# First loads of an eight-core transformer kernel held back by SyncE; query weights and transposed context cut into pieces

### What is the reference?

```python
def _L0_xattn_ref(x, media, media_mask, ln_q_g, ln_q_b, Wq, Wkv, Wo, attn_gate, ln_ff_g, ln_ff_b, W1, W2, ff_gate):
    scale = DIM_HEAD ** (-0.5)                  # HEADS = 16, DIM_HEAD = 64, DIM = 256
    qn = layernorm(x, ln_q_g, ln_q_b)
    q = qn @ Wq * scale
    kv = media @ Wkv                            # media: 1444 rows of 128
    k, v = jnp.split(kv, 2, axis=-1)
    q, k, v = (split_heads(q), split_heads(k), split_heads(v))
    sim = jnp.einsum('bhid,bhjd->bhij', q, k)
    sim = jnp.where(media_mask[:, None, None, :], sim, neg_inf)
    attn = jax.nn.softmax(sim, axis=-1)
    out = jnp.einsum('bhij,bhjd->bhid', attn, v)
    out = out.transpose(0, 2, 1, 3).reshape(x.shape[0], x.shape[1], INNER)
    x = x + jnp.tanh(attn_gate) * (out @ Wo)
    h = layernorm(x, ln_ff_g, ln_ff_b)
    h = jax.nn.gelu(h @ W1, approximate=False) @ W2
    return x + jnp.tanh(ff_gate) * h
# layer 1: rms norm, causal self-attention with rotary positions, 16-head
#          attention to the same context, gated expert feed-forward
# layers 2 and 3: attention to a projected memory, gate, rms norm
```

### What does the change do?

SyncE loads `wq` in two halves (output columns 0 to 511 and 512 to 1023) and the transposed context in the three column pieces, each on its own semaphore. It now waits between loads: for x before it issues `wk0`, for the first half of `wq` before the context pieces, for the second half before the mask, and for `wk0` before the context in rows. TensorE waits for one half of `wq` at a time, ScalarE for one piece of the context at a time. The five loads of `wo`, `w1`, `w2` and the two `qkv` share one semaphore (`mid`), and the gates share `wv0`'s.

```diff
--- before.py
+++ after.py
@@ -239,7 +239,7 @@
 
 
         load = {n: sem(f"load_{n}") for n in [
-            "x", "consts", "pos", "ctxT", "wq", "wk0", "gates", "mask", "ctx", "wv0", "wo", "w12", "qkv", "rot", "d1", "l1att", "kst0", "kst1", "kst2", "kst3",
+            "x", "consts", "pos", "ctxT0", "ctxT1", "ctxT2", "wq0", "wq1", "wk0", "mask", "ctx", "wv0", "mid", "rot", "d1", "l1att", "kst0", "kst1", "kst2", "kst3",
             "mem", "gu", "down"]}
         consts = sem("consts")
         mean_mm, centred, squared, var_mm = sem("mean_mm"), sem("centred"), sem("squared"), sem("var_mm")
@@ -339,12 +339,19 @@
                 sp.dma_start(dst, src).then_inc(load[s], 16)
 
             ld(x[:, :, :], ins["xT"], "x")
+            half = F0 // 2
+            ld(wq[:, :, 0:half], ins["wq"][:, :, 0:half], "wq0")
             ld(vec[:, :], ins["vec"], "consts")
-            ld(wq, ins["wq"], "wq")
+            ld(wq[:, :, half:F0], ins["wq"][:, :, half:F0], "wq1")
+            sp.wait_ge(load["x"], 16)
             ld(wk0, ins["wk0"], "wk0")
-            ld(rawT[:, :], ins["ctxT"], "ctxT")
+            sp.wait_ge(load["wq0"], 16)
+            for j, (k0, k1) in enumerate(PIECES):
+                ld(rawT[:, k0:k1], ins["ctxT"][:, k0:k1], f"ctxT{j}")
+            sp.wait_ge(load["wq1"], 16)
             ld(mask_u8, ins["mask"].partition_broadcast(P), "mask")
             ld(ident[:, :], ins["ident"], "mask")
+            sp.wait_ge(load["wk0"], 16)
             ld(rawn[:, 0:FULL, :], ins["ctx"][0:FULL * P, :].rearrange("(c p) d -> p c d", p=P), "ctx")
             ld(rawn[0:TAIL, FULL:CHUNKS, :], ins["ctx"][FULL * P:SK, :].rearrange("(c p) d -> p c d", p=TAIL), "ctx")
             ld(postab, ins["postab"], "pos")
@@ -352,13 +359,13 @@
             ld(tt_i, ins["tt"].partition_broadcast(P), "pos")
             ld(hmask8[:, :], ins["hmask8"], "pos")
             ld(hmask4[:, :], ins["hmask4"], "pos")
-            ld(tgate[:, :], ins["gates"].partition_broadcast(P), "gates")
+            ld(tgate[:, :], ins["gates"].partition_broadcast(P), "wv0")
             ld(wv0, ins["wv0"], "wv0")
-            ld(wo, ins["wo"], "wo")
-            ld(w1, ins["w1"], "w12")
-            ld(w2, ins["w2"], "w12")
+            ld(wo, ins["wo"], "mid")
+            ld(w1, ins["w1"], "mid")
+            ld(w2, ins["w2"], "mid")
             for e in range(2):
-                ld(wqkv[:, e, :, :], ins["qkv"][e], "qkv")
+                ld(wqkv[:, e, :, :], ins["qkv"][e], "mid")
             for e in range(2):
                 ld(wdn1[:, e, :, :], ins["dense1"][e], "d1")
             ld(wck[:, :], ins["wck"], "l1att")
@@ -481,8 +488,9 @@
             var(0)
             start_clock(EARLY[2])
             pe.wait_ge(norm_ok, 2)
-            pe.wait_ge(load["wq"], 16)
             for m in range(M0):
+                if m % 4 == 0:
+                    pe.wait_ge(load[f"wq{m // 4}"], 16)
                 last = dense(ps[:, 2 + m // 4, (m % 4) * S:(m % 4 + 1) * S],
                              [(wq[:, c, m * P:(m + 1) * P], xn[:, c, :]) for c in range(C)])
                 if m % 4 == 3:
@@ -588,7 +596,7 @@
                     if k == len(UNITS0) - 1 and s < NP:
                         k_piece(s)
                     if k == len(UNITS0) - 1 and s == C0_STEP:
-                        pe.wait_ge(load["wv0"], 16)
+                        pe.wait_ge(load["wv0"], 32)
                         pe.wait_ge(a["o_ev"], k)
                         pe.wait_ge(k_fin, NP)
                         c0_heads(range(8)).then_inc(a["c_mm"], 1)
@@ -601,7 +609,7 @@
                                          start=p_ == 0, stop=p_ == M0 - 1)
                 return last
 
-            pe.wait_ge(load["wo"], 16)
+            pe.wait_ge(load["mid"], 16 * 5)
             pe.wait_ge(gfold, C + 1)
             pe.wait_ge(a["c_ev"], 2)
             o0_rows(0, 4)
@@ -616,7 +624,7 @@
                 last = pe.matmul(ps[:, 0, 0:S], wo_mean[:, p_:p_ + 1].to_broadcast([P, P]), big8[:, p_, :],
                                  start=p_ == 0, stop=p_ == M0 - 1)
             last.then_inc(mean_mm, 1)
-            pe.wait_ge(load["w12"], 32)
+            pe.wait_ge(load["mid"], 16 * 5)
             for c in range(C):
                 pe.wait_ge(norm_ok, 2 + c + 1)
                 for m in range(M0):
@@ -639,7 +647,7 @@
 
             var(2)
             pe.wait_ge(xe_l, 1)
-            pe.wait_ge(load["qkv"], 32)
+            pe.wait_ge(load["mid"], 16 * 5)
             for m in range(4):
                 if m == 2:
                     pe.wait_ge(cv_ok, 1)
@@ -1047,13 +1055,13 @@
                    .then_inc(ev["q0"], 1)
             def t0_hi(j):
                 k0, k1 = PIECES[j]
+                act.wait_ge(load[f"ctxT{j}"], 16)
                 act.activation(thi[:, k0:k1], rawT[:, k0:k1], ACT.Copy).then_inc(a["t_hi"], 1)
 
             def q0_hi(xq):
                 act.wait_ge(a["q_mm"], xq + 1)
                 act.activation(qhi[:, 4 * S * xq:4 * S * (xq + 1)], ps[:, 4 + xq, 0:4 * S], ACT.Copy).then_inc(a["q_hi"], 1)
 
-            act.wait_ge(load["ctxT"], 16)
             t0_hi(0)
             q0_hi(0)
             t0_hi(1)
@@ -1110,13 +1118,13 @@
                         rb0_out(k)
                     if k == len(UNITS0) - 2 and s < M0:
                         if s == 0:
-                            act.wait_ge(load["wo"], 16)
+                            act.wait_ge(load["mid"], 16 * 5)
                         wait(act, wo_sums, s - 2)
                         act.activation(unused[:, s % 3, :], wo[:, s, :], ACT.Copy, scale=1.0 / D, accum_out=wo_mean[:, s:s + 1])\
                            .then_inc(wo_sums, 1)
                     if k == 0 and s == CHUNKS - 1:
                         table(TANH)
-                        act.wait_ge(load["gates"], 16)
+                        act.wait_ge(load["wv0"], 32)
                         act.activation(tgate[:, :], tgate[:, :], ACT.Tanh).then_inc(gates_ok, 1)
                     if k == 1 and s == 0:
                         table(LN_EXP)
```

### What did one profiled run look like?

How to read it: one execution, slowest core, us unless ns; L and a number is a source line. 1 busy time by engine, 2 the same in 40 slices (tenths; PEclk the granted TensorE clock), 3 DMA queues, 4 the chain that set the end, 5 groups by cost and what they waited for, 6 DMA issues and landing times.

```text
span 220.8 us, 4207 instructions; the slowest of 8 cores (219.9 to 220.8 us)
## 1 busy us (share of the span) xinstructions
PE 207.9 (94%) x1621; PEld 169.2 (77%) x1621; DVE 126.3 (57%) x329; ACT 117.4 (53%) x264; POOL 30.8 (14%) x46
## 2 busy tenths in 40 slices
PE   6999899999999999999999999899999799999891
PEld 5997788879978968899987687577777557858491
DVE  0159986668669748413027829897871503165563
ACT  2167766787649955505444921077688233054643
POOL 3006910020000420085000006600000000000000
PEclk9999999999999999999999999999999999999996
DMA  4993899940000000012443442993000000000000
GB/s 81 300 239 41 342 345 323 296 174 0 3 0 0 0 0 3 0 46 39 70 73 67 69 70 52 301 312 129 3 0 3 4 0 0 4 0 0 0 3 19
DMA packets 9238, 18.82 MB, mean 85 GB/s; under 512 B 1946, under 2 KB 6530, under 8 KB 8706
## 3 DMA queue, kind: packets, MB, share of 16 engines
q1 hardware_dynamic: 9218, 18.55, 30.5%
HBM read 16.22 MB, written 0.10 MB: 74 GB/s over the span
## 4 chain that ended last, share of the span: by engine, by line
PE 73%; DVE 16%; ACT 6%; issue 2%; DMA 1%; DVEq 0%; ACTq 0%
PE ps L539 11%; PE ps L514 7%; PE ps L523 7%; PE ps L445 6%; DVE negmin L1469 5%; PE ps L792 5%; PE ps L862 4%; PE ps L806 4%; DVE wide L1336 3%; PE ps L879 2%; PE ps L758 2%; PE ps L943 2%; PE ps L475 2%; PE ps L922 2%; PE ps L623 2%
## 5 line engine op out<-in xcount | busy, mean ns | idle before, releaser
L539 PE MATMUL ps<-pt,split 128*128 128x384 f32 (+5 forms) x144 | 35.8, 362 | 0.8 <-DVE pt L1357 0.8
L1080 ACT ACTIVATE pt<-ps 128x384 fp32r<-128x384 f32 (+5 forms) x48 | 23.6, 501 | 19.5 <-PE ps L523 19.5
L1357 DVE TENSOR_TENSOR pt<-ps,pt 128x384 fp32r<-128x384 f32 (+5 forms) x48 | 27.1, 569 | 11.7 <-ACT pt L1080 11.4
L514 PE MATMUL ps<-split,qr 128*128 128x512 f32 (+3 forms) x117 | 31.5, 398 | 0.2 <-DVE negmin L1336 0.2
L1188 ACT ACTIVATE wide<-ps 128x400 f32<-128x400 f32 (+1 forms) x48 | 20.9, 504 | 15.0 <-PE ps L792 15.0
L1336 DVE CUSTOM_DVE_ANT_0 wide<-ps,bias 128x512 f32<-128x512 f32 (+3 forms) x39 | 24.7, 654 | 5.3 <-PE ps L514 5.2
L539 PEld LDWEIGHTS ps<-pt,split 128*128 128x128 f32 (+1 forms) x144 | 23.9, 189 | 4.6 <-DVE pt L1357 2.4
L523 PE MATMUL ps<-ident,wide 128*128 128x128 f32 (+1 forms) x156 | 25.0, 273 | 0.6 <-ACT wide L1073 0.6
L1469 DVE TENSOR_REDUCE negmin<-ps 128x1 f32<-128x512 f32 (+1 forms) x39 | 23.1, 649 | 3.8 <-PE ps L758 3.2
L523 PEld LDWEIGHTS ps<-ident,wide 128*128 128x128 f32 (+1 forms) x156 | 19.3, 137 | 5.2 <-issue 1.4
L514 PEld LDWEIGHTS ps<-split,qr 128*128 128x128 f32 (+1 forms) x117 | 19.8, 185 | 3.1 <-issue 0.6
(11 more groups left out here) (234 smaller groups left out, 326.7 us busy)
## 6 DMA issues: line engine op xcount, KB each, us to landing
early<-in_gu SPq DMA_DIRECT2D x4, 688.0 KB, 8.6
early<-in_w SPq DMA_DIRECT2D x2, 1024.0 KB, 13.2
wqkv<-in_qkv SPq DMA_DIRECT2D x2, 768.0 KB, 15.8
split<-bias SPq DMA_DIRECT2D x32, 45.1 KB
early<-in_down SPq DMA_DIRECT2D x2, 640.0 KB, 11.2
early<-in_wq SPq DMA_DIRECT2D x1, 1024.0 KB, 7.7
early<-in_wo SPq DMA_DIRECT2D x1, 1024.0 KB, 10.7
wgate<-in_wgate SPq DMA_DIRECT2D x2, 512.0 KB, 11.5
```

The costliest lines, as they stand in the source:

```text
L514: last = pe.matmul(dst, w[:, col:col + m], v[:, k0:k1], start=i == 0, stop=i == 2)
L539: last = pe.matmul(ps[:, 6, 0:w], lh[0:kr, c, :], rh[0:kr, tt % RING, 0:w], start=c == 0 and i == 0, stop=c == CHUNKS - 1 and i == 2)
L1080: act.activation(pthi[0:kr, tt % RING, 0:w], ps[0:kr, 3 + tt % RING, 0:w], ACT.Copy).then_inc(a["pt_hi"], 1)
L1357: dve.tensor_tensor(ptlo[0:kr, tt % RING, 0:w], ps[0:kr, 3 + tt % RING, 0:w], pthi[0:kr, tt % RING, 0:w].bitcast(FP32), ALU.subtract).then ...
```

### What were the times without the change?

| what | value |
|---|---|
| median of 3 runs | 223.65 us (222.69 to 225.88) |
| profiled execution, its own time | 222.55 us |
| span of its slowest core (core 5) | 220.8 us |
| spans of the 8 cores | 219.9 to 220.8 us |
| granted TensorE clock, mean of each core | 0.991 to 0.998 |
| TensorE matmul busy | 207.9 us, 94% |
| VectorE, ScalarE, GpSimd busy | 126.3, 117.4, 30.8 us |
| data moved in the first 60 us | 11.81 MB of the 18.82 MB in all |
| transfer of x, wq, wk0, transposed context: issue to landing | 2.7, 7.7, 9.0, 10.8 us |

### What happened to the run time?

Run time stayed within half a per cent, up by 0.3%.

The changed kernel takes 223.53 us (median of 20 runs, 222.61 and up), the kernel before 222.77 us over 20 runs. The ratio is 1.003, with a 95% interval of 1.0017 to 1.0044: about 0.7 us slower, clear of noise, well inside 2%. Ratios leave out runs in which one die was disturbed, as in the one of 245.51 us here, so a median and a ratio can differ a little.

What follows compares the result with a forecast made beforehand. The prediction took the slowest core's span as the bound, its path in the first 16 us running through filler matmuls. Its sum was 223.65 - 0.4 = about 223.2 us, range 221.6 to 224.9.

Steps and rivals of the forecast that it cites:

- bringing the query weights earlier gives the slowest core about 0 us: First 16 us, core 5: filler matmuls, not a load, set the start of the query matmuls at 9.68 us; gain about 0.
- the list of what moves: Loads behind the waits, said to move the other way: context in rows issued later, merged semaphores first waited for late.
- no longer share bandwidth with those in front: Held-back loads in SyncE's queue: the context in rows should land no later than now, with about 9 us left.
- keeps its length: Core 5, slowest of eight spans from 219.9 to 220.8 us, stays; the slowest falls by 0 to 0.9, taken as 0.4.
- The waits for query weights and context on cores 7 and 2: Before the change core 7 idles 1.3 us for query weights, core 2 0.7 for transposed context; these should go.
- about 9 us of slack: Context in rows reaches GpSimd at 18.59 us, first product at 29.85; the first quarter needs 1.98, leaving about 9.
- The merged semaphores: Shared load semaphores: first waited for in the third group of heads, long after the loads have landed.
- the other side: Four SyncE waits delay later loads 8 to 10 us, first products 3 us late: 226.7 us; over 2% slower 0.02.

### Why was the prediction wrong?

**The main cause.** The change took 223.53 us against 222.77 (ratio 1.003, 1.0017 to 1.0044) because SyncE's holds (its waits between loads) and the new place of the norm weights in the queue make loads late that nobody had to wait for long, on some cores and not on others, and the time is that of the slowest core. With holds and order taken back and the cut into halves and pieces kept, the kernel measured 0.9981 of the kernel before (0.9962 to 1.0000). Each of the two alone, put on those halves and pieces, makes it slower than before (each ratio to the kernel before on the same chip): the holds 1.0077 and, on another chip, 1.0087; the late norm weights 1.0057. The moved line alone, in the kernel before, 1.0050. The change has both and costs less than either: 1.003, and 1.0018 (0.9991 to 1.0045) when measured again on another chip.

**That bringing the query weights earlier gives the slowest core about 0 us** was right for the core that was slowest in the profile. Its path ran through 18 filler matmuls up to the query matmuls at 9.68 us, and the cut of the query weights, measured with no holds, is worth 0 to 0.4% together with that of the context.

**The step that failed first: the list of what moves.** The prediction named the loads behind the waits, and said nothing of the 16 KB of norm weights (so their cost stood at 0 in its sum), though the diff puts their load behind the first half of the query weights. They had landed 1.8 to 2.7 us after issue; behind 512 KB they took 4.3 to 6.7, and VectorE stood 2.2 to 3.9 us until they came on five cores, 2.1 us of that on core 1 for them alone. On that core, the slowest after the change, TensorE started the query matmuls at 9.69 us in place of the 8.86 of the same core before. The Trainium skill, "DMA: Bandwidth & Descriptors", section "Two DMAs through the same engine are not ordered", says that within one queue of one engine descriptors start in order; the trace agrees, since on that core the norm weights, issued 0.7 us behind that half, were used at 8.59 us, 0.3 after it had landed.

**The step that failed second: loads behind a hold "no longer share bandwidth with those in front" and so land no later than before.** They land later. The context in rows, of which this was said, reached GpSimd at 20.0 us in the mean of the eight cores, and at 18.8 before; that cost nothing. The identity did cost: on core 1 it landed at 13.8 us before (issued at 3.94, 9.9 us on its way) and at 17.3 after (issued at 10.28, 7.0 us). The transfer got shorter by 2.9 us and the issue later by 6.3. ScalarE waits for it before it makes the mask's bias only because identity and mask share a semaphore. Not all of this delay is the holds': with the halves and pieces alone SyncE issued the identity at 6.2 to 8.1 us, and it landed at 15.6 us in the mean of eight cores, where it was 14.6 before and 15.3 and 16.5 in two profiles of the change. With the holds and the norm weights in front it was 16.7 and 16.8.

**The step that failed third: the core that was slowest, core 5, keeps its length, so the time falls by 0 to 0.9 us.** Core 5 did keep it (220.8 and 220.6 us). But 219.3 to 221.6 is a wider spread than 219.9 to 220.8, with other cores at its end: core 1 by its late loads, and core 7 (221.1 us) by filler matmuls of 4.06 us, with no load late. Which core is the slowest changes from run to run: over 31 runs of the kernel before on one chip every one of the eight was it in some. So the one slowest core of one profile was no basis for the time of all. Forecast was 0.4 us less; measured was 0.7 more.

**What was right.** The waits for query weights and context on cores 7 and 2 went away, though core 4 got one of 0.5 us for the context. The context in rows came 3.4 us later to GpSimd on core 1 (21.62 for 18.26 us) and cost nothing, as there were about 9 us of slack behind it. The merged semaphores play no part; the gates' one is waited for in the first group of heads and not in the third, but on core 1 it was complete at about 28 us and first needed at 46.8. The 3 us and 226.7 us of the other side were too dark: the holds did move the issue of the context in rows back by 5.4 to 8.6 us, but on the slowest core the first product came at 30.84 us, 1 us late. The time lies in the range; its direction is what missed. That 223.53 us lies so near the forecast 223.2 is luck: the forecast started from 223.65, a median of three runs, and 20 runs of the kernel before gave 222.77, from which 0.4 less would have been about 222.4.

**Why two losses make less than one.** With the holds in place, moving the norm weights back to the front made the kernel slower (1.0087 beside 1.0018 for the change itself on one chip; on another it took 1.0077). The traces show one thing that fits. In front, the norm weights put off the first half of the query weights; the hold that waits for this half then lets the context go at 7.8 and 8.1 us in the mean of eight cores, where it went at 6.9 and 7.3 in the two profiles of the change. In the worst cases the context piece itself is waited for, 2.1 and 2.4 us on the two slowest cores of one of these kernels' profiles, TensorE idles, and its granted clock falls to 0.50 and 0.51. In the profile of the same kernel on the other chip it is the first half of the query weights (1.7 us) and the identity (2.6 us) that the slowest core waits for. The late norm weights in turn are partly hidden behind the filler matmuls, which end at 7.7 to 10.2 us. That this is the whole of it was not isolated. Nor was it tried which of the holds, that for the first half of the query weights ahead of the context above all, is the dear one; of the single holds only that ahead of the mask was measured, and it costs nothing clear (1.0005, 0.9981 to 1.0028).

### What carries over to other kernels?

When a diff reorders a queue of loads, list every load with its place before and after, the smallest too, and put beside each the time at which it is first used: a 16 KB load behind 1024 KB cost about 1.1 us here (ratio 1.0050). Give a load that is needed late a semaphore of its own: the identity, which no matmul reads before 28.0 us, made ScalarE wait from 15.9 to 17.3 us with the mask on one core only because the two shared one (whether mending this helps was not tried). Don't hold a load back for the sake of those in front unless it has more slack than the hold is long; the passage saved (2.9 us) was less than half the issue lost (6.3 us) for the identity on core 1. In a kernel timed by its slowest core, look at all cores, and in more than one execution. In one profile the mean start of the eight cores moved by 0.1 us and the slowest by 1.0; over 11 runs on another chip the mean span of the cores rose by 0.5 us (220.6 to 221.1) and that of the slowest by 0.5 too (221.6 to 222.0). With the holds and the norm weights in front the mean there rose by 0.9 and the slowest by 1.7.

### What was not expected of the hardware?

The 18 filler matmuls in front of the queries took from 2.20 us to 4.06 us, on different cores of the same execution, with the granted clock given as 1.00 in those stretches. One of the stretches of the core with 4.06 us (us; busy us of PE, PEld, DVE, ACT, POOL; granted clock; DMA share; GB/s):

```profile
8.00:9.00 1.00, 1.00 (x7) 1.00 (x6) 0.17 (x1) 0.00 (x0) 0.00 (x0) 1.00 0.83 295
```

So a core's start differs by up to 1.9 us before any load comes into play, and a wait that one core feels is hidden on the next. The profile's clock column alone does not show that; the durations of like matmuls do.

A TensorE that had stood idle near 8 to 10 us, or near 14 to 16 us, showed on some cores a granted clock of 0.50 afterwards, while it was fully busy again: in the changed kernel with its holds taken out, one core idled from 7.6 to 10.3 us, stood at 0.50 from 12 to 15 us, and 32 query matmuls took 5.44 us for 3.71. A late load in the first 16 us can so cost about twice: 2.66 us of waiting and 1.7 of slow matmuls. It need not: in the kernel before with the norm weights moved behind the query weights, one core idled 2.50 us and took 5.45 us for these matmuls, another idled 2.38 us and took 3.81.

In the kernel before, the two loads with nothing large in front of them took much the same time whatever their size: the norm weights, 16 KB, 1.8 to 2.7 us, and x, 100 KB, 2.0 to 2.7.
